# A split last layer norm and a smaller lag between two interleaved work lists

## What was changed

The last tile of the last stage gets another epilogue, which does the layer norm of partitions 0 to 63 and of 64 to 127 as two separate chains, each followed by a store of 64 rows. `LAG` goes from 8 to 5. Nothing else differs; `emit_ln` is unchanged, and with `defer_out=True` it leaves its last instruction (L728) to be emitted by the caller.

```diff
@@ down_units
-            units.append(epi)
+
+            def epi_last(db=db, par=par, row0=row0, wt=wt):
+                p3 = wt % 3
+                P.dma("sd", f"xr{p3}", lambda s: s.dma_start(
+                    x2s_sb[:, p3, :], x2_d[row0:row0 + 128, :]),
+                    reads=(f"x2d_{wt}",), writes=(f"x2s{p3}",),
+                    note=f"x2 rd wt{wt}")
+                finA = emit_ln(
+                    P, nc, bank2(db)[0:64], x2s_sb[0:64, p3, :], par,
+                    x0_sb[0:64, par, :], (f"pb{db}", f"pb{db + 1}"),
+                    (f"x2s{p3}",), f"x0_{par}", silu_sb[0:64], lnst_sb[0:64],
+                    silu_sb[0:64, 1 - par, :], (f"silu{1 - par}",),
+                    f"LN2 st{st} wt{wt}A", r_slot_prefix="silu",
+                    in0_scale=FS, defer_out=True)
+                finB = emit_ln(
+                    P, nc, bank2(db)[64:128], x2s_sb[64:128, p3, :], 1 - par,
+                    x0_sb[64:128, par, :], (f"pb{db}", f"pb{db + 1}"),
+                    (f"x2s{p3}",), "x0B", silu_sb[64:128], lnst_sb[64:128],
+                    silu_sb[64:128, par, :], ("siluB1",),
+                    f"LN2 st{st} wt{wt}B", r_slot_prefix="siluB",
+                    in0_scale=FS, defer_out=True)
+                finA()
+                P.dma("sd", f"st{par}", lambda s: s.dma_start(
+                    y_d[row0:row0 + 64, :], x0_sb[0:64, par, :]),
+                    reads=(f"x0_{par}",), writes=(), note=f"store wt{wt}A")
+                finB()
+                P.dma("sd", f"st{1 - par}", lambda s: s.dma_start(
+                    y_d[row0 + 64:row0 + 128, :], x0_sb[64:128, par, :]),
+                    reads=("x0B",), writes=(), note=f"store wt{wt}B")
+
+            units.append(epi_last if (st == NST - 1 and wt == NBLK * 2 - 1)
+                         else epi)
             return units
@@ emit_downseg
-            LAG = 8
+            LAG = 5
```

## What the kernel has to compute

```python
# x: (1, 16384, 1024); 16 heads of 64 share one key and one value head; windows of 256
q = x @ q_w.T                      # (L, 1024)
kv = x @ kv_w.T; k, v = kv[..., :64], kv[..., 64:]
# within each window of 256 tokens, for every head:
attn = softmax(qb @ kb.T * 64**-0.5)
out = (attn @ vb) @ proj_w.T + proj_b
x = layernorm(x + out)             # over 1024, eps 1e-5
gate = x @ (w_gate / 127).T        # hidden 3072, weights are integers
up = x @ (w_up / 127).T
x = layernorm(x + (silu(gate) * up) @ (w_down / 127).T)
```

## The kernel as it stood

| | before |
|---|---|
| median of 2 runs | 961.32 us (958.73 to 963.91) |
| the profiled execution: time, span | 960.85 us, 959.0 us |
| spans of the 8 cores | 945.6 to 959.0 us |
| mean granted TensorE clock of the cores | 0.914 to 0.924 |
| PE busy | 796.6 us (83%) |
| DVE busy | 320.8 us (33%) |
| ACT busy | 240.5 us (25%) |
| chain that ended last | PE 62%, DMA 13%, DVE 10%, issue 8%, ACT 6% |

### Its profile

How to read it: one execution, slowest core, us unless ns; L and a number is a source line. 1 busy time by engine, 2 the same in 40 slices (tenths; PEclk the granted TensorE clock), 3 DMA queues, 4 the chain that set the end, 5 groups by cost and what they waited for, 6 DMA issues and landing times.

```text
span 959.0 us, 12562 instructions; the slowest of 8 cores (945.6 to 959.0 us)
## 1 busy us (share of the span) xinstructions
PE 796.6 (83%) x4214; PEld 353.4 (37%) x4288; DVE 320.8 (33%) x538; ACT 240.5 (25%) x745; POOL 118.1 (12%) x232
## 2 busy tenths in 40 slices
PE   6767777657989899967889887875898989999996
PEld 6123333223434444422334433332343444443332
DVE  0157776222122222201555656533212221111111
ACT  0055554112121111110434444312212111111111
POOL 2000000001212233200000010000222223310000
PEclk9578888788999999986999999688999999999999
DMA  8961020324434455381111131022444444421121
GB/s 116 258 160 22 13 57 1 87 78 142 135 113 139 142 154 154 121 133 36 46 44 45 45 89 56 23 99 79 152 143 121 142 143 150 152 84 57 67 69 60
DMA packets 46956, 94.13 MB, mean 98 GB/s; under 512 B 5552, under 2 KB 5552, under 8 KB 46896
## 3 DMA queue, kind: packets, MB, share of 16 engines
q0 software_dynamic: 37520, 67.91, 27.4%
q1 hardware_dynamic: 9376, 25.43, 8.2%
HBM read 63.44 MB, written 12.58 MB: 79 GB/s over the span
## 4 chain that ended last, share of the span: by engine, by line
PE 62%; DMA 13%; DVE 10%; issue 8%; ACT 6%; SPq 0%; DVEq 0%; POOL 0%; ACTq 0%; POOLq 0%
PE ps L264 59%; DMA wqsb<-wq 5%; DMA x<-xtm 5%; PE ps L381 2%; DMA xbf<-xfm 2%; DVE pool L389 2%; ACT pool L349 2%; ACT r L718 2%; DVE r L710 2%; DVE silu L710 2%; ACT silu L718 1%; DVE x2s L728 1%; DVE pool L366 1%; DVE pool L407 1%; DVE xbf L456 1%
## 5 line engine op out<-in xcount | busy, mean ns | idle before, releaser
L264 PE MATMUL ps<-xbf,wuw 128*128 128x512 bf16 x750 | 184.4, 386 | 13.7 <-DVE hbuf L594 12.6
L264 PE MATMUL ps<-xbf,wgw 128*128 128x512 bf16 x754 | 181.5, 382 | 14.5 <-DVE xbf L456 13.7
L264 PE MATMUL ps<-wdres,hbuf 128*128 128x512 bf16 x746 | 177.0, 379 | 10.4 <-PE ps L264 1.6
L594 DVE SCALAR_TENSOR_TENSOR hbuf<-ps,silu 128x512 bf16<-128x512 f32 x96 | 66.4, 692 | 268.6 <-PE ps L264 264.2
L349 ACT ACTIVATE pool<-ps 128x256 bf16<-128x256 f32 x256 | 98.0, 383 | 148.1 <-PE ps L264 125.4
L589 ACT ACTIVATE silu<-ps 128x512 f32<-128x512 f32 x96 | 56.9, 597 | 276.2 <-PE ps L264 276.1
L264 PEld LDWEIGHTS ps<-xbf,wuw 128*128 128x128 bf16 x768 | 75.7, 99 | 107.5 <-issue 20.8
L264 PEld LDWEIGHTS ps<-xbf,wgw 128*128 128x128 bf16 x768 | 74.9, 98 | 105.9 <-issue 18.9
L264 PEld LDWEIGHTS ps<-wdres,hbuf 128*128 128x128 bf16 x768 | 69.7, 97 | 109.5 <-issue 36.4
L564 POOL DMA_DIRECT2D wgw<-wg x96 | 50.8, 529 | 341.5 <-PE ps L264 341.5
L264 PE MATMUL ps<-xbf,wqsb 128*128 128x512 bf16 x246 | 78.8, 462 | 14.2 <-DVE pool L389 7.6
(11 more groups left out here) (55 smaller groups left out, 353.9 us busy)
## 6 DMA issues: line engine op xcount, KB each, us to landing
wgw<-wg POOLq DMA_DIRECT2D x96, 256.0 KB, 2.6
wuw<-wu POOLq DMA_DIRECT2D x96, 256.0 KB, 2.6
x<-xtm SPq DMA_DIRECT2D x16, 512.0 KB, 4.1
y<-x SPq DMA_DIRECT2D x16, 512.0 KB, 2.9
wdres<-wd POOLq DMA_DIRECT2D x1, 6144.0 KB, 50.1
wqsb<-wq POOLq DMA_DIRECT2D x18, 256.0 KB, 4.0
xbf<-xfm POOLq DMA_DIRECT2D x2, 2048.0 KB, 19.3
x2scr<-x2s SPq DMA_DIRECT2D x16, 256.0 KB, 2.2
```

The source lines that it names most:

```text
L264: last = t.matmul(o, l, r, start=st_, stop=sp, tile_position=tpos)
L594: return v.scalar_tensor_tensor(H_sb[:, m, n * 512:(n + 1) * 512], bank(6)[:, 0:512], FS, silu_sb[:, par, n * 512:(n + 1) * 512], ALU.mult ...
```

## On the chip

Run time went up by 2.0%.

The changed kernel took 982.13 us (median of 9 runs), beside 962.96 us for the kernel before (8 runs). The ratio is 1.0204, with a 95% interval of 1.0183 to 1.0225, so it is about 20 us slower. Executions in which a die was disturbed are left out of every ratio here, which leaves 2 to 10 executions of each experiment. The times of the experiments are such a ratio times the median of the kernel before beside it.

What follows compares the result with a forecast made beforehand. TensorE's order of work was taken as the bound: 961.3 + 4 (wait) + 3 (layer norm) - 4 (steps alone) + 1.7 (tail) = 966, taken as 965 us since the layer norm stall may be partly hidden; range 957 to 972.

Steps and rivals of the forecast that it cites:

- The layer norm of tile 0 would now stand before the first scores: Stage 0, between prefix and first scores: ACT needs its chain before the first exponentials, second scores their bank; 2 to 4 us more.
- The rest of the stretch would run as before: Stage 0's interleaved down groups and attention steps after the first scores: the prediction gave no separate cost for them.
- The wait for the load of `xbf`, ahead of the prefix, grows by about 4 us: Start of stage 0's down projection: five groups, not seven, precede the 6.46 us wait, so it grows about 4 us.
- The steps that run alone give back 4 us: After stage 0's last down matmul: one chain stage and half a query projection move under down groups, 7 us becoming 3.
- The split tail costs 1.7 us: Last tile's epilogue: two chains on ACT write the last output about 2 us later; the tail loses about 1.7 us.
- The 0.3 us that the half-size store was to give back: End of the kernel: half the bytes in the last store may return 0.3 us.
- The way to over 2% slower, by the low clock behind the longer wait: TensorE stays at low clock through the first moved down groups and chain stages, later stages late: about 982 us; chance 0.04.

## Looking back

### Why the prediction was wrong

The forecast was 965 us, within 2%, and the kernel took 982 us. The main cause is one that the prediction named but counted once. The smaller lag puts the second layer norm of a tile of stage 0 right ahead of the next attention step, and it costs time there in tiles 0 to 4 and not in tile 0 alone (behind tile 5's step stand two down groups instead of one, and the halts are gone). On ScalarE (ACT) the step's exponentials then wait for the layer norm, which itself waits for its sum on VectorE, and TensorE halts, because the next scores go to the banks that these exponentials have still to read. With only seven of these epilogues emitted three steps later, and every matmul where it was, the kernel took 960 us, and the interleaved stretch of down groups and attention steps 145.2 us instead of 167.7 us.

- **The layer norm of tile 0 would now stand before the first scores and cost 2 to 4 us.** Right in kind, wrong in size and in number. This is the step that failed. With the prefix (keys, values and first queries) put back behind six down groups and the epilogue of tile 0, the kernel was about 7 us faster and the stretch 9.2 us shorter, of which 2.8 us was work that had only moved: tile 0 alone cost some 6.5 us. And the collision returned in the tiles after it: from one tile's layer norm to the next took 24.9, 24.9, 23.4 and 26.2 us instead of 21.1 to 21.8 us. The prediction moved the two ends of the interleaving and took its middle as unchanged. But a tile's 7 units (six down groups and the epilogue with the layer norm) go with 5.9 entries of the attention list, and these repeat after 6 (four steps and two query halves). So a shift by three units shifts every epilogue against its neighbours by nearly the same amount.
- **The rest of the stretch would run as before** (the sum has no term for it). It took 26.8 us more, of which some 8 us was moved work. 8.2 us were halts, and some 11 us was work at the lower clock: after tile 2, halts of 1.03, 0.81 and 0.51 us came before a down group of 2.76 us instead of 1.90 us. With a lag of 12, which is 5 plus the 7 units of a tile, and no wait for `xbf` at all, the same halts and much the same periods came back, and the kernel took 975 us, with 8.4 us more of steps run alone.
- **The wait for the load of `xbf`, ahead of the prefix, grows by about 4 us.** It grew by 2.9 us on the core compared, 6.46 to 9.40 us: TensorE stopped 3.7 us earlier, and the load landed 0.7 us earlier. The form was right.
- **The steps that run alone give back 4 us.** They got shorter by 8.1 us, as against the 7 us that the sum had for them. It was two chain steps and a query half that moved, not one step and a query half, and their new place takes 4.3 us rather than 3, an estimate from 1.73 us for a query half and 1.3 us for a step where nothing waits. The gain was some 4 us all the same, by luck: the two errors cancel.
- **The split tail costs 1.7 us.** From the end of the last matmul to the end it took 9.6 us instead of 7.6 us: 2.0 us. The two halves' squares took 1.15 us each, like the whole one, and the last store was issued 1.8 us later. The 0.3 us that the half-size store was to give back no run shows: it took 3.2 us from issue to the end, against 2.9 us.
- **The way to over 2% slower, by the low clock behind the longer wait.** It had the time of 982 us right and the cause wrong, so that was luck. With the longer wait kept and the epilogues moved, the loss was gone. The low clock did cost a little there: from the first matmul of the prefix to the next down group it took 24.4 us instead of 22.7 us, with the second query half at the lower clock.

The Trainium skill, in "TensorE: Matmul & The Clock Gate", section "Architectural detail: the array is 16× 32×32, not 1× 128×128", says that "ACT/DVE are strict FIFO". The trace agrees: ACT idled 4.43 us in front of the layer norm's square, and the exponentials behind it came only after it, at 506.58 us, though their scores were ready 2.6 us earlier. For the tail, "VectorE: DVE Perf Modes" of the Trainium skill, section "Why `tensor_reduce` can't reduce along partition axis", says that the data streams along the free dimension through independent lanes. The trace agrees: the sum over 64 partitions of 1024 elements took 1.22 us, and that over 128 partitions 1.22 us.

How much is halts and how much the clock shows in the tiles: one with the halts at full clock took 23.4 us, some 1.9 us over the kernel before, and one in which the clock fell as well 24.9 to 26.2 us. What stays open is why the clock fell after some of these halts and not after others, and why epilogues put right before the same steps in the order of the old lag cost only 2.7 us. A down group stands there between the query half and the step, and the layer norm's sum runs under it; that fits the trace, but no run tried that group alone. No run tried the sum ahead of the query half's evacuation on VectorE either, which would let it start up to 2.4 us earlier (an estimate: the tile's last matmul ended at 500.8 us and the sum started at 503.26 us).

### What to carry to other kernels

When two periodic lists of work are interleaved, look at a shift of one against the other in every period, not only at the ends: list which instruction follows which on each in-order queue, and what TensorE has to do before it needs the result. Long work that nobody waits for, such as a store's layer norm, belongs where the main engine has work that needs neither that queue nor its buffers; here moving seven epilogues by three steps took the kernel from 982 to 960 us. In these traces half the partitions took an instruction the same time, so splitting the last tile by partitions made two chains of the full length on one queue.

### What the runs showed of the hardware

- Three halts of 1.03, 0.81 and 0.51 us within 3 us of one another, with single small matmuls between them, were followed by matmuls at the lower clock (a down group 2.76 us, transposes 1.01 instead of 0.62 us). The same halts are no sure sign of it: after tile 3 on core 3 they were 0.94, 0.82 and 0.51 us, and on core 4 after tiles 1 to 3 0.89 to 1.03, 0.81 and 0.44 to 0.51 us, and the clock stayed up (down groups 1.90 us each, periods 23.3 to 23.4 us).
- The pattern repeats to 0.2 us: cores 0, 1, 2, 3, 5 and 7 of the changed kernel show the same row of periods, though their prefixes ended up to 14 us apart. Core 6 had 24.7 and 20.7 us in two places (26.2 and 19.1 on the others), and so had core 4, with 23.3 and 23.4 us in two more.
- The last store of 256 KB took no less from issue to the end (3.2 us) than one of 512 KB (2.9 us).
